# Moving VectorE side work of an attention and expert kernel into the wide heads

## The diff under test

- `route` starts at chunk 64 as before, but in heads 4 to 6 it goes on once a step instead of once a chunk. Its seven pairs of comparisons are split into single operations with a chunk or step between, and the reduction to ranks is cut into eight pieces instead of four. The chunks at which TensorE makes the prefix sums, at which the lists begin and at which they are read follow later (110, 147 and 283 for 86, 126 and 262).
- `invert` becomes a generator of four parts. It runs in head 8 of the next batch, one part each second chunk, where it ran whole in the middle of head 4. Its store is issued in head 9 instead of head 5.
- `guard` runs in head 9 and later of batch 1, one operation each fourth chunk, where it ran one each chunk from head 5 on.
- The 72 expert tiles are spread from 0.68 instead of 0.63 batches on, to 3.28 batches as before.

```diff
--- before.py
+++ after.py
@@ -44,11 +44,11 @@
 SLOTS_IN = TILES_IN * TILE_IN
 WGU = 2 * DC * I
 WROW = WGU + D
-FF_FROM, FF_TO = 63, 328
+FF_FROM, FF_TO = 68, 328
 GROUP = 4
-ROUTE_FROM = 64
-PREFIX_AT = 86
-LIST_FROM, ORDER_AT = 126, 262
+ROUTE_FROM, SIDE_FROM = 64, 8
+PREFIX_AT = 110
+LIST_FROM, ORDER_AT = 147, 283
 FF_PARTS = {"turn": (0, 0), "take": (0, 1), "gate": (2, 0), "up": (3, 0), "tanh": (3, 1), "hid": (3, 2), "down": (5, 0), "y": (5, 1)}
 MIX_FROM, MIX_TO = 333, 393
 BIAS = 1 + 3 * HD
@@ -944,10 +944,13 @@
     at = Steps(dve, keep["inverted"], 6)
     at.begin(b)
     at(v.reciprocal(recip[:], sums[:]))
+    yield
     v.tensor_tensor(least[:], least[:], recip[:], ALU.min)
     at(v.tensor_tensor(most[:], most[:], recip[:], ALU.max))
+    yield
     at(v.tensor_copy(parts[:, 0, :], recip[:]))
     at(v.tensor_tensor(recip[:], recip[:], parts[:, 0, :], ALU.subtract))
+    yield
     at(v.tensor_copy(parts[:, 1, :], recip[:]))
     at(v.tensor_tensor(parts[:, 2, :], recip[:], parts[:, 1, :], ALU.subtract))
     at.end()
@@ -1133,7 +1136,7 @@
                         store_head(sp, keep, n - 1, o_out)
                     if b > 0 and h == 2:
                         load_sums(b - 1)
-                    if b > 0 and h == 5:
+                    if b > 0 and h == SIDE_FROM + 1:
                         store_recips(b - 1)
                     if n + 2 < BH:
 
@@ -1369,7 +1372,7 @@
                         dve.wait_ge(recip_out, 48 * b)
                     else:
                         dve.wait_ge(extreme, 1)
-                    invert(dve, v, keep, b)
+                    yield from invert(dve, v, keep, b)
 
                 def take_tile(i):
                     dve.wait_ge(ff_turned, i + 1)
@@ -1441,7 +1444,7 @@
 
                 def route():
 
-                    at = Steps(dve, route_step, 59)
+                    at = Steps(dve, route_step, 63)
                     at.begin(0)
                     at(v.memset(beat.rearrange("p t e f -> p (t e f)"), 0.0))
                     yield
@@ -1467,10 +1470,11 @@
                     for e in range(E - 1):
                         mine, rest = choice[:, :, e:e + 1].broadcast_to([P, NT, E - 1 - e]), choice[:, :, e + 1:E]
                         v.tensor_tensor(beat[:, :, e + 1:E, e], mine, rest, ALU.is_ge)
+                        yield
                         at(v.tensor_tensor(beat[:, :, e, e + 1:E], mine, rest, ALU.is_lt))
                         yield
-                    for q in range(4):
-                        some = slice(q * NT // 4, (q + 1) * NT // 4)
+                    for q in range(8):
+                        some = slice(q * NT // 8, (q + 1) * NT // 8)
                         at(v.tensor_reduce(rank[:, some, :], beat[:, some], AX.X, ALU.add))
                         yield
                     v.tensor_scalar(chosen[:], rank, 1.5, None, ALU.is_lt).then_inc(marked, 1)
@@ -1571,6 +1575,7 @@
                 for n in range(2):
                     stage_v(n)
                 routing, guarding, marking = route(), guard(), listing()
+                inverting = [reciprocals(b) for b in range(B - 1)]
                 v.memset(least[:], 1.0)
                 v.memset(most[:], 1.0).then_inc(extreme, 1)
                 undo = keep["undo"][:, 3:4]
@@ -1583,7 +1588,7 @@
                     for i, c in enumerate(chunks):
                         if CHUNKS[c].folds:
                             fade(b, c)
-                        if b == 0 and c >= ROUTE_FROM:
+                        if b == 0 and c >= ROUTE_FROM and (h > 6 or c == STEPS[CHUNKS[c].step].chunks[-1]):
                             next(routing, None)
                         if b == 0 and c >= LIST_FROM:
                             next(marking, None)
@@ -1593,9 +1598,9 @@
                             read_out(n - 1)
                         if i == half and n + 1 < BH:
                             turn_k(n + 1)
-                        if i == half and h == 4 and b > 0:
-                            reciprocals(b - 1)
-                        if b == 1 and h >= 5:
+                        if b > 0 and h == SIDE_FROM and i % 2 == 0:
+                            next(inverting[b - 1], None)
+                        if b == 1 and h > SIDE_FROM and i % 4 == 0:
                             next(guarding, None)
                         for tile in ff_due("take", NC * b + c):
                             take_tile(tile)
@@ -1797,7 +1802,8 @@
                     finish(j)
                     if j == 2:
                         dve.wait_ge(sums_in, 16)
-                        invert(dve, v, keep, B - 1)
+                        for _ in invert(dve, v, keep, B - 1):
+                            pass
                         check()
                 dve.wait_ge(counted, 1)
                 v.tensor_scalar(keep["redo"][0:1, :], G[0:1, D:D + 1], P + H - 0.5, None, ALU.is_lt)
```

## What the kernel has to compute

```python
xn = _layernorm(x, axis=-1)
# attention, for 4 batches and 16 heads
scores = jnp.einsum('bhqd,bhkd->bhqk', q, k) / math.sqrt(Hd)
bias = -slopes[:, None, None] * rel            # slopes = 2 ** (-8 h / 16), rel = |i - j|
probs = jax.nn.softmax(scores + bias[None], axis=-1)
s = einsum(probs, v) @ W_out.T + b_out
# experts
scores = jax.nn.sigmoid(xn @ router_weight.T)
...   # the better of two groups of experts, then the best 2 in it, weights normed to 1
y = jnp.einsum('tei,eih->teh', _silu(g) * u, w_down)
routed = jnp.einsum('teh,te->th', y, comb)
shared = _silu(xn @ sw_gate) * (xn @ sw_up) @ sw_down
out = x + s * _silu(routed + shared)
```

## The kernel as it stood

| what | value |
|---|---|
| median of 3 runs | 2119.53 us (2115.04 to 2122.58) |
| the profiled execution's own time | 2124.53 us |
| its span | 2122.5 us |
| mean granted TensorE clock | 0.97 |
| TensorE matmul busy | 1909.4 us (90%) |
| ScalarE busy | 1710.7 us (81%) |
| VectorE busy | 1049.5 us (49%) |
| GpSimd busy | 463.0 us (22%) |

### One profiled run, no edit

How to read it: one execution, slowest core, us unless ns; L and a number is a source line. 1 busy time by engine, 2 the same in 40 slices (tenths; PEclk the granted TensorE clock), 3 DMA queues, 4 the chain that set the end, 5 groups by cost and what they waited for, 6 DMA issues and landing times. The chain is left out here.

```text
span 2122.5 us, 41898 instructions
## 1 busy us (share of the span) xinstructions
PE 1909.4 (90%) x15981; PEld 691.8 (33%) x15982; DVE 1049.5 (49%) x2696; ACT 1710.7 (81%) x2076; POOL 463.0 (22%) x486
## 2 busy tenths in 40 slices
PE   2989998899999988999999988999999898888887
PEld 1556552222233323333333333333334321111243
DVE  4868757888333453333334543333335434344255
ACT  2878777899988867888888878888888789889933
POOL 0223310000222102222222022222220115455100
PEclk8999998999999989999999999999999999899999
DMA  9668753221333534333435433343435333434393
GB/s 316 201 215 260 230 151 83 51 51 37 94 114 102 134 77 120 104 106 93 117 94 136 104 100 106 100 115 95 120 95 141 96 82 103 116 95 121 117 277 131
DMA packets 193576, 265.23 MB, mean 125 GB/s; under 512 B 83104, under 2 KB 149984, under 8 KB 193120
## 3 DMA queue, kind: packets, MB, share of 16 engines
q1 hardware_dynamic: 160352, 171.26, 29.7%
q0 software_dynamic: 24576, 82.86, 13.2%
q10 hardware_dynamic: 8448, 8.39, 1.1%
HBM read 180.09 MB, written 90.46 MB: 127 GB/s over the span
## 5 line engine op out<-in xcount | busy, mean ns | idle before, releaser
L1329 ACT ACTIVATE probs_att<-SC_att 128x1024 f32<-128x1024 f32 (+8 forms) x1656 | 1446.8, 937 | 187.6 <-PE SC_att L1216 166.5
L1239 PE MATMUL O_att<-probs_att,V_att 128*32 128x512 f32 (+7 forms) x8192 | 874.7, 495 | 28.5 <-DVE probs_att L1355 26.1
L1355 DVE TENSOR_TENSOR probs_att<-probs_att,decay 128x128 f32<-128x128 f32 x1024 | 292.6, 291 | 771.4 <-ACT probs_att L1329 738.9
L1216 PE MATMUL SC_att<-Q,K_turned_att 64*128 64x512 f16 (+6 forms) x2124 | 441.7, 334 | 64.5 <-ACT probs_att L1329 53.5
L1216 PE MATMUL SC_att<-Q,K 64*128 64x512 f16 (+9 forms) x2100 | 405.0, 315 | 37.7 <-ACT probs_att L1329 21.1
L1216 PEld LDWEIGHTS SC_att<-Q,K_turned_att 64*128 64x128 f16 x2124 | 123.4, 93 | 773.3 <-ACT probs_att L1329 544.2
L1239 PEld LDWEIGHTS O_att<-probs_att,V_att 128*32 128x32 f32 x8192 | 167.0, 109 | 232.2 <-issue 173.9
L1172 POOL DMA_DIRECT2D ys<-ys_att x72 | 54.2, 753 | 855.1 <-DVE ys_att L1408 855.1
L1216 PEld LDWEIGHTS SC_att<-Q,K 64*128 64x128 f16 (+1 forms) x2100 | 123.3, 95 | 123.2 <-ACT probs_att L1329 69.0
L1180 POOL DMA_INDIRECT x<-ys,place x128 | 123.6, 966 | 117.7 <-ACT probs_att L1329 78.3
L1167 POOL DMA_INDIRECT x<-xn,row_of_att x144 | 137.5, 955 | 49.3 <-issue 43.6
(11 more groups left out here) (188 smaller groups left out, 1528.1 us busy)
## 6 DMA issues: line engine op xcount, KB each, us to landing
K<-k_stack SPq DMA_DIRECT2D x128, 256.0 KB
Q<-q_stack SPq DMA_DIRECT2D x128, 256.0 KB
ys<-ys_att POOLq DMA_DIRECT2D x72, 256.0 KB
x<-in_x SPq DMA_DIRECT2D x24, 512.0 KB, 6.2
k_stack<-inverse SPq DMA_DIRECT2D x96, 128.0 KB
q_stack<-inverse SPq DMA_DIRECT2D x96, 128.0 KB
xn<-x_tok SPq DMA_DIRECT2D x16, 512.0 KB, 6.2
values<-v_block_tok SPq DMA_DIRECT2D x16, 512.0 KB, 5.4
```

The costliest lines, as they stand in the source:

```text
L1216: mm = pe.matmul(SC[:, c % SLOTS, at:at + x1 - x0], K[par][side or 0][rows, k * P:(k + 1) * P], Q[par][rows, x0:x1], start=True, stop=True)
L1239: mm = pe.matmul(O[VW * g:VW * (g + 1), par, col:col + width * len(mine)], V[par][:, k, :], spans[:, j0:j0 + BPB * (len(mine) - 1) + 1:BPB ...
L1329: nc.scalar.activation(probs[chunk.step % DEPTH][:, chunk.base:chunk.base + chunk.width], SC[:, c % SLOTS, start:start + chunk.width], ACT ...
L1355: v.tensor_tensor(diag, diag, decay[:, chunk.head, :], ALU.mult).then_inc(faded, 1)
```

## On the chip

Run time went down by 1.5%.

The changed kernel takes 2088.12 us (median of 6 runs, 2084.08 to 2091.03), where the kernel before takes 2117.76 us beside it. The ratio is 0.9853 with a 95% interval of 0.9834 to 0.9873: 31 us less (0.0147 of 2117.76; the two medians differ by 29.6), where 21 were forecast.

A forecast was written before the change was run, and what follows sets the result against it. ScalarE and TensorE share the limit in most of the span, VectorE limits heads 4 to 6 of batch 0. Savings of 9 + 6 + 3 + 3 = 21 us from 2119.5 give 2099 us, range 2087 to 2111.

The forecast's parts named there:

- 9 us for the choice of experts: Heads 4 to 6 of batch 0: some 15 us lost between 340 and 400 us, 9 us of them counted as saved.
- 6 in batch 1: Batch 1, inversion in head 4 with the proof behind it: 5 us lost, plus 1 us for what follows.
- 3 each in batches 2 and 3: Inversion in front of head 4's fades: 3 us estimated in batch 2 at clock 0.83, 3 us unseen in batch 3.
- the tiles at zero: Later and denser expert tiles, 2.60 batches for 2.65, add no work and count as zero.
- the clock as forecast: Heads 4 to 6 of batch 0: clock falls to 0.87, then 0.61, so a stall is paid again in slow matmuls.
- wide heads have room: Heads 8 and 9: steps over 2 us, VectorE idle over half, so parts of at most 1.75 us should hide.

## Afterwards

### Why the prediction was right in direction and a third too small

The forecast was 2099 us, in a range of 2087 to 2111; measured were 2088.12 us, at the fast end of it. It added up 9 us for the choice of experts, 12 us for the inversion of the softmax sums with the proof that the windows are wide enough (6 in batch 1, 3 each in batches 2 and 3), and nothing for the later start of the expert tiles.

**The step that failed: the tiles at zero.** The forecast said that later and denser tiles add no work and so count nothing. With the start of the tiles moved alone, from 0.63 to 0.68 batches, the kernel took 2111.42 us where the kernel before took 2121.37, a ratio of 0.9959: 9 us of the 10 that the forecast lacks. They cost 2.5 and 1.2 us in the wide heads of batches 1 and 2, but heads 4 to 7 became 5.1 and 4.4 us shorter. The forecast did not ask where in VectorE's order the tiles' parts fall against other work. In batch 1 they fell right behind the proof's operations, TensorE stood 4.68 us for a tile's input and ScalarE 6.88 us for scores. The gain in batch 2 is not explained: most of it lies in head 6, where TensorE had stood for 1.69 us with VectorE nearly idle.

**The main cause of the gain.** VectorE's side work stood in long pieces in front of the fades, its products at the diagonal, which TensorE waits for in its own order. In head 4 of each of batches 1 to 3 the whole inversion, 4 us, made TensorE stand for 3.21 us, and the granted clock was 0.50 for some 6 us from the end of the pause on. Cut into parts of at most 1.75 us, in the same head, the same work left the clock at 1.00 and the head at 13.7 us for 19.7; the kernel took 2078.84 us for 2092.09. In batch 0 the choice of experts did the same: VectorE was busy for 16.9 to 18.9 us of each 20 in heads 4 to 6, and the clock fell to 0.61. By the runs these two make 19 of the 31 us, and the tiles 9.

What single parts were worth, in runs that put back or made one part: the inversion 12 us (0.9912 with it whole in head 4 again, 0.9853 changed), the tiles' new place 9 us (0.9959 alone), the choice of experts 7 us (0.9886 with it as before), the proof nothing that shows (0.9847 with it back in head 5). Together 28 of 31 us. Each is uncertain by 3 to 9 us, and three were undone and one made alone, so that the sum comes near 31 is a check and not a proof.

**Choice of experts: forecast 9 of 15 lost us; right in place, with the clock as forecast.** Heads 4 to 7 of batch 0 became 12.7 us shorter, and the granted clock rose from 0.61 to 1.00 between 360 and 380 us. Five us were lost again in head 12 (39.0 us, with the earlier lists 33.9), which the forecast did not have. Net 7.

**Inversion: forecast 3 us each in batches 2 and 3; half of what a head shows, and the sum right in part by luck.** Head 4 fell from 19.5 and 19.4 us to 13.8. The term was read off a clock of 0.83 in a window of 1200 to 1220 us, without a working. The timeline gives the price directly: 3.21 us idle in front of the fade, then the low clock, 6 us in all from 4 us of VectorE work. The Trainium skill ("TensorE: Matmul & The Clock Gate", section "HAM oscillation — how this bites in real kernels") tells of a kernel whose array clock fell in each wait for a DMA, so that the next work started at the slow clock. By that rule, the trace agrees for a wait on VectorE: the matmuls behind the pause took 1.08 us for 0.64. In the timed runs the inversion in all three batches is worth 12 us, just what the forecast had for it and the proof together. The lengths of head 4 show 17 us for it. Against these the term was too small, against the times it was right, and what makes the difference was not found.

**Why it hides now: the forecast said that wide heads have room; half of it.** They have: in heads 8 and 9 of batch 1 of the kernel before, VectorE was busy for 6.6 to 8.2 us of each 20, at a clock of 1.00. But the room was not needed. In parts of at most 1.75 us inside head 4 the inversion cost next to nothing either: ratio 0.985, head 4 at 13.7 us, head 3, in whose tail the first part fell, 0.5 us longer. Whole in head 8 it took 1.9, 0.1 and 3.3 us in the three batches, TensorE stood for up to 1.78 us and kept its clock, and the kernel took 6.9 us more than with the parts in head 4. The cut was enough by itself; the move alone was not.

**Batch 1: forecast 6 us with the proof; heads 4 and 5 together lost 11.6 us.** Of that 6.7 are in head 4. The forecast took 5 us from a window of 760 to 780 us, which holds the low clock behind the inversion and also the first part of the stall in head 5, where the proof's operations met a tile's parts. That meeting made most of the 4.9 us of head 5. Moving the tiles alone removes it, and moving the proof back does not bring it again.

### What to carry to other kernels

In an engine's fixed order, look for the longest run of side operations between two that another engine waits for, and cut it to less than what the buffers hold (here parts of 1.75 us fitted and 4 us did not); where there is a choice, cut first and move second. Price a stall from the length of the unit of work it lies in (here one head) beside the same unit without it, never from a window that cuts it, and add the slow clock behind it. After a change of positions, look at the places where periodic work now falls on other work: the same shift that removes one meeting makes another, and try each part alone as well as undone, since the gain can lie in the part that was thought to be free.

### What the runs showed of the hardware

- A pause of TensorE of 3.21 us in head 4 of batch 2 was followed by a clock of 0.50, the lower level of 1.2 GHz, from 1209 to 1215 us. A pause of 1.78 us in a wide head, with TensorE otherwise busy, left it at 1.00. But in head 4 of batch 0 the clock was 0.50 from 355 us on, right behind a pause of 1.86 us, with shorter pauses of 1.32, 0.59 and 0.31 us in the 8 us ahead of it. It stayed there to 375 us, with further pauses of up to 2.03 us. So the length of one pause does not by itself tell these cases apart.
- A reciprocal of 256 columns took 1.75 us where a subtraction of as many took 0.43 us. The Trainium skill ("VectorE: DVE Perf Modes", section "The TRN2 errata — SBUF-src ops pay a fixed extra latency per instruction") gives a formula for two-tensor float32 operations by which the subtraction is 0.424 us (an estimate from the formula); the trace agrees with 0.426.
- Of the pair of comparisons that write 448 elements, the one whose output steps over 8 elements each time took 2.12 us. The one that writes adjacent elements took 0.82 us by its record, which overlaps the first by 0.37 us, and 0.63 us where it stands alone in the changed kernel. The first is the longest single operation of the choice of experts.
- In four kernels that ran in one set, heads 8 to 15 of batch 3, in which tokens are gathered, took 255 to 259 us, in the other four 263 to 265 us, with kernels that don't differ there. Why is open.
